# Moving maxima, spreads, normalisations, statistics and one gate within a two-layer cross-attention kernel

## The diff under test

In the first layer's steps 0 to 3, TensorE issues unit 2 of the next step's maxima right behind unit 1, ahead of the second part of the weighting and of score unit 2. In the cross attention, the fourth spread of the inverse denominators goes from the end of quad 1 to quad 2, behind the product with V; the turn of row tile 2 of quad 0 goes ahead of the scores of tile 2; in quad 2 the last output piece goes behind the turns. VectorE follows: in quad 1 the first normalisation and the read of that turn move forward, the third normalisation goes from the end of quad 1 into quad 2 behind the first maxima, the fourth behind the second maxima, and the reads of the last turns go ahead of the inverses and of the last residual. The statistics of a piece are taken right behind its residual, and only their aggregation stays at the end. In the last stage ScalarE does the third gate ahead of the copy of the last weighted quad.

```diff
--- before.py
+++ after.py
@@ -644,14 +644,13 @@
                 else:
                     hold(HOLD0, bank(("turn0", 0))[:, 1, :])
                 scores0(n, 0, 1)
-                maxima0(n + 1, 1)
+                maxima0(n + 1, 1, 2)
                 if n > 0:
                     weigh0(n - 1, 1)
                 else:
                     pe.wait_ge(full_done, 6)
                     hold(HOLD0, PV)
                 scores0(n, 2)
-                maxima0(n + 1, 2)
                 scores0(n, 3)
                 maxima0(n + 1, 3)
                 scores0(n, 4)
@@ -1103,11 +1102,14 @@
                     scores_q(c, 1)
                     if c >= 2:
                         weigh_q(c - 2)
+                    if c == 2:
+                        spread_inverse(1, 3)
                     turn_q(c - 1, 0, 1)
                     if c + 1 < QUADS:
                         key_features(c + 1)
                     if c == 1:
                         spread_inverse(1, 0)
+                        turn_q(0, 2)
                     if c == 2:
                         piece_out(1, 1, 0)
                     if c == 3:
@@ -1115,7 +1117,8 @@
                     if c == 5:
                         piece_out(2, 0, 0)
                     scores_q(c, 2)
-                    turn_q(c - 1, 2)
+                    if c > 1:
+                        turn_q(c - 1, 2)
                     if c == 1:
                         spread_inverse(1, 1)
                     if c == 2:
@@ -1124,14 +1127,13 @@
                     if c == 5:
                         piece_out(2, 0, 1)
                     scores_q(c, 3)
+                    turn_q(c - 1, 3, 4)
                     if c == 2:
                         piece_out(1, 1, 3)
-                    turn_q(c - 1, 3, 4)
                     if c == 6:
                         turn3(3, 0)
                     if c == 1:
                         spread_inverse(1, 2)
-                        spread_inverse(1, 3)
                     if c == 5:
                         piece_out(2, 0, 2)
                         piece_out(2, 0, 3)
@@ -1736,8 +1738,8 @@
             gate(0)
             weighted_q(QUADS - 2)
             gate(1)
+            gate(2)
             weighted_q(QUADS - 1)
-            gate(2)
             gate(3)
             act.preload_act_table_set(exp_ln)
             root_last(0)
@@ -1837,6 +1839,12 @@
                 for t in range(count):
                     ins = dve.bn_stats(st6[:, s + t, :], src[:, first + t, :])
                 link(ins)
+                variances(n, b, part)
+
+            def variances(n, b, part=None):
+
+                first, count = rows_of(b, part)
+                s = first % TB
                 for t in range(count):
                     ins = dve.bn_aggr(mv[:, s + t, :], st6[:, s + t, :])
                 link(ins)
@@ -2018,9 +2026,11 @@
                 dve.wait_ge(bias_done[n], b + 1)
                 x = X[:, TB * b + t, :]
                 dve.tensor_tensor(x, bank(("o", n, b, t))[:, 0, 0:D], x, ALU.add).then_inc(o_read[n], 1)
+                dve.wait_ge(o_read[n], count)
+                ins = dve.bn_stats(st6[:, t, :], x)
                 if t == TB - 1:
-                    dve.wait_ge(o_read[n], count)
-                    statistics(n + 1, X, b)
+                    link(ins)
+                    variances(n + 1, b)
 
             def self_attention():
 
@@ -2092,23 +2102,28 @@
                             inverse_q(c - 1, 3)
                         maxima_q(c, 0)
                     if c == 2:
+                        normalise(1, 2)
+                    maxima_q(c, 1)
+                    if c == 2:
                         normalise(1, 3)
-                    maxima_q(c, 1)
                     read_turn(c - 1, 0, 1)
                     inverse_q(c, 0)
+                    if c == 1:
+                        normalise(1, 0)
                     if c + 1 < QUADS:
                         key_features(c + 1)
                     if c == 7:
                         trailing_features(3, 0)
                     if c == 1:
-                        normalise(1, 0)
+                        read_turn(0, 2)
                     if c == 2:
                         residual_piece(1, 1, 0)
                     if c == 5:
                         residual_piece(2, 0, 0)
                     maxima_q(c, 2)
                     inverse_q(c, 1)
-                    read_turn(c - 1, 2)
+                    if c > 1:
+                        read_turn(c - 1, 2)
                     if c == 2:
                         residual_piece(1, 1, 1)
                         residual_piece(1, 1, 2)
@@ -2119,13 +2134,11 @@
                     maxima_q(c, 3)
                     if c == 1:
                         normalise(1, 1)
+                    read_turn(c - 1, 3, 4)
+                    inverse_q(c, 2)
                     if c == 2:
-                        inverse_q(c, 2)
+                        inverse_q(c, 3)
                         residual_piece(1, 1, 3)
-                    read_turn(c - 1, 3, 4)
-                    if c == 1:
-                        normalise(1, 2)
-                    inverse_q(c, 3 if c == 2 else 2)
                     if c == 5:
                         residual_piece(2, 0, 2)
                         inverse_q(c, 3)
```

## What the kernel has to compute

```python
# layer 0, 16 heads of 8
q, k, v = x @ Wq + bq, ctx @ Wk + bk, ctx @ Wv + bv
out = softmax(q k^T * 8**-0.5) v @ Wo + bo
x = x + out + gelu(ln(out) @ W1 + b1) @ W2 + b2
# layer 1, 16 heads of 64
x = attn(ln(x), ln(x)) + x            # self attention, 512 keys
x = attn(ln(x), ctx) + x              # cross attention, 154 keys
a, gate = split(ln(x) @ Wp + bp)
return a * gelu(gate) @ Wf + bf + x
```

## Baseline

| | us |
|---|---|
| median of 3 runs | 436.43 |
| lowest, highest | 435.84, 436.69 |
| the profiled execution's own time | 436.55 |
| its span | 434.7 |
| TensorE matmul busy | 416.4 (96%) |
| VectorE busy | 269.5 (62%) |
| ScalarE busy | 246.9 (57%) |
| GpSimd busy | 228.4 (53%) |

### Profiler output for the unedited kernel

The page is one execution under the profiler, slowest core; times in us unless marked ns, Lnnn a source line. Parts: engine busy times, 40 slices in busy tenths (PEclk is TensorE's granted clock), DMA queues, the critical chain, the costliest instruction groups (busy, mean ns, idle before and its releaser), DMA issues.

```text
span 434.7 us, 7112 instructions
## 1 busy us (share of the span) xinstructions
PE 416.4 (96%) x2652; PEld 278.1 (64%) x2652; DVE 269.5 (62%) x502; ACT 246.9 (57%) x547; POOL 228.4 (53%) x245
## 2 busy tenths in 40 slices
PE   8999999999999999999999999999889899999897
PEld 5644664576655766565666586555669667766597
DVE  2676836686884667557766745804965665566354
ACT  3855465565558465565565506647743777486333
POOL 5688101037884699346664547667332746566010
PEclk9999999999999999999999999999999999999999
DMA  7700000000000100000000100002001000000001
GB/s 240 248 2 2 2 2 0 2 0 2 0 2 1 38 2 0 2 0 2 0 2 0 50 8 32 2 0 75 0 2 48 2 0 2 2 1 2 0 2 48
DMA packets 8145, 8.89 MB, mean 20 GB/s; under 512 B 560, under 2 KB 6384, under 8 KB 8112
## 3 DMA queue, kind: packets, MB, share of 16 engines
q1 hardware_dynamic: 8112, 8.45, 6.2%
HBM read 7.92 MB, written 0.52 MB: 19 GB/s over the span
## 4 chain that ended last, share of the span: by engine, by line
PE 81%; DVE 11%; ACT 4%; issue 2%; POOL 1%; POOLq 0%
PE PV L813 13%; PE ST L782 11%; PE ST L401 6%; PE M L759 4%; PE ST L784 4%; PE ST L859 2%; ACT PT L1579 2%; PE ST L933 2%; PE ST L735 2%; DVE maxw L1983 2%; PE DEN L827 2%; PE ST L905 2%; PE ST L961 2%; PE ST L737 2%; PE M L846 2%
## 5 line engine op out<-in xcount | busy, mean ns | idle before, releaser
L1941 DVE TENSOR_REDUCE maxw<-M 128x1 f32<-128x512 f32 x128 | 83.8, 688 | 35.1 <-PE M L759 34.7
L1361 POOL TENSOR_TENSOR psums<-psums,PT 128x1024 f32<-128x1024 f32 x32 | 76.5, 2390 | 2.5
L1357 POOL TENSOR_TENSOR psums<-PT 128x1024 f32<-128x1024 f32 x16 | 38.2, 2388 | 74.0 <-ACT PT L1532 73.8
L782 PE MATMUL ST<-R 64*128 64x512 f32 x384 | 71.8, 400 | 0.5 <-DVE R L1977 0.5
L813 PE MATMUL PV<-PT,V 128*64 128x512 f32 x256 | 58.7, 599 | 0.0
L1380 POOL TENSOR_TENSOR PT<-PT,maxw 128x512 f32<-128x512 f32 x32 | 34.6, 1082 | 44.7 <-DVE maxw L1990 44.7
L782 PEld LDWEIGHTS ST<-R 64*128 64x128 f32 x384 | 46.5, 184 | 17.2 <-issue 11.5
L759 PE MATMUL M<-R 64*128 64x512 f32 x128 | 55.8, 447 | 0.0
L1579 ACT ACTIVATE PT<-ST,maxw 128x154 f32<-128x154 f32 x96 | 36.0, 394 | 19.8 <-DVE maxw L1983 19.6
L1532 ACT ACTIVATE PT<-ST 128x512 f32<-128x512 f32 x64 | 34.5, 595 | 9.6 <-PE ST L784 9.4
L813 PEld LDWEIGHTS PV<-PT,V 128*64 128x64 f32 x256 | 16.9, 136 | 35.3 <-issue 35.2
(11 more groups left out here) (310 smaller groups left out, 889.9 us busy)
## 6 DMA issues: line engine op xcount, KB each, us to landing
Wo<-in_wo SPq DMA_DIRECT2D x2, 512.0 KB, 6.4
xnT<-in_xT SPq DMA_DIRECT2D x2, 256.0 KB, 3.2
psums<-in_sel SPq DMA_DIRECT2D x1, 512.0 KB, 6.4
X<-in_x SPq DMA_DIRECT2D x1, 512.0 KB, 7.7
w<-in_w SPq DMA_DIRECT2D x2, 256.0 KB, 7.9
PT<-in_wq SPq DMA_DIRECT2D x1, 512.0 KB, 8.5
PT<-in_wk SPq DMA_DIRECT2D x1, 512.0 KB, 8.6
PT<-in_wv SPq DMA_DIRECT2D x1, 512.0 KB, 7.8
```

What stands on the lines that cost most here:

```text
L782: return pe.matmul(u[:, h, :], R[head(h), g % 3, part_k, 1, k], R[head(h), g % 3, part_q, 0, :], start=(n == 0), stop=False)
L1357: ins = pool.tensor_tensor(u, p[:, 0], p[:, 1], ALU.add)
L1361: ins = pool.tensor_tensor(u, u, p[:, c], ALU.add)
L1941: dve.tensor_reduce(maxw[:, g % 2, 0, at:at + 1], take()[:, :], AX, ALU.max, negate=True).then_inc(m_free, 1)
```

## On the chip

Run time went down by 1.1%.

The changed kernel takes 431.66 us (median of 3 runs, 430.97 to 431.77) against 436.43 us. The ratio is 0.9889 with a 95% interval of 0.9875 to 0.9902, so it is 4.8 us faster.

The account below looks back on a forecast made before the run. TensorE was taken to bound the kernel, with only waits to go. Last stage -1.0 us, first layer -0.8 and quads -1.7 made -3.5 us in all: 433.0 us, range 431.3 to 434.9.

Parts of the forecast that it names:

- That only waits go and no work: Whole kernel: TensorE waits for VectorE or GpSimd in a chain; moved instructions have the same work, so only waits can go.
- Last stage: Output product waits 1.02 us for the third product of gate and value; with the gate ahead, -1.0 us, nothing absorbing it.
- First layer: VectorE's 0.65 us idle ahead of the second unit of maxima goes; 0.2 us counted for each of four steps: -0.8 us.
- First product with V: Quads: product waits 0.94 us for the fourth normalisation, now later; its spread now stands behind that product, so 0.4 us counted.
- Second product with V: Quads: product waits 0.54 us for the read of a turn that stood behind the statistics; all of that should go.
- Layer norm's turn: Quads: turn waits 0.74 us for GpSimd, which gets the last inverse about two microseconds earlier; all of it should go.
- The rival: Cross attention: output pieces and reads wait 1.22 us for the fourth normalisation, adding 2.4 us: 437.9 us; chance of slower 0.05.

## Looking back

### Why the prediction had the direction and most of the places, and put the gain too low

The prediction gave 433.0 us with a range of 431.3 to 434.9, that is 3.5 us of gain; the kernel takes 431.66 us, 4.8 us less than before. The cause of the outcome: TensorE bounds the kernel, at five places what it waited for now comes earlier, and no later wait took back more than about 0.1 us of any. Between starts on TensorE in the traces, the gains are 1.36 us in the first layer, 1.21 us at the first product with V in quads 1 and 2, 0.60 us at the second one, 0.61 us at the layer norm's turn, and 1.18 us in the last stage: 4.96 us, where the prediction had counted 0.8, 0.4, 0.54, 0.74 and 1.0.

That the range held the time is in part luck. Its two reasons, half of some gains lost and another waiting place opening, lead to more than 433.0 us only; for the side on which the kernel came out it gave none.

- **That only waits go and no work: right for TensorE.** Its busy time is 416.4 us before and 415.5 after, with the same 2652 matmuls, and the stretch from quad 4 to the last quad, where nothing was changed, measures 56.82 us before and 56.78 after. VectorE is busy 2.1 us longer, which no distance on TensorE shows.
- **Last stage, said to give 1.0 us because the output product waits for the third gate: right.** With this edit alone the kernel took 435.02 us against 436.27, and the output product started 4.38 us after the last product with V in place of 5.56. The 0.16 us above the wait of 1.02 is overlap: with nothing to wait for, the product starts 0.16 us before the modelled end of the one ahead of it.
- **First layer, said to give 0.2 us in each of four steps: the term was mis-sized.** The prediction held that the product of the third unit of maxima stays bound to TensorE's work, so that VectorE's 0.65 us of idle time ahead of the second unit are mostly moved to the third. VectorE does wait there, but only 0.27 us, where 0.45 had been allowed. The other 0.38 us are saved (turns of the maxima 4.90 us apart, before 5.28; 0.44 us in the first step, 0.22 in the last of the four). With this edit alone the kernel took 434.61 us against 436.28, and the stretch up to the cross attention's second quad shrank by 1.32 us.
- **First product with V, said to give 0.4 us: the largest miss, measured at 1.21 us.** The step that failed is that only the fourth spread of the inverse denominators and the fourth normalisation counted. With these and the third normalisation put back, 0.62 us were lost. The other half was not seen: the first normalisation was moved into a time in which VectorE idled 0.95 us for ScalarE's key features. With it, the turn of row tile 2 and the read of that turn put back, 0.63 us were lost. The wait at the product became longer (1.27 us after 0.94), so its length alone misleads: a spread had been moved past the waiting product, and the wait ended earlier.
- **Second product with V, said to gain 0.54 us because the read of a turn stood behind the statistics: right in size (0.60 us), and the read's place was what counted.** Splitting the statistics over the pieces was part of the change, yet with whole statistics and the new order of reads no distance moved by more than 0.06 us.
- **Layer norm's turn, said to gain all of its 0.74 us wait because GpSimd gets its last inverse earlier: right in kind, 0.61 us in size.** The inverse does come 2.25 us earlier, counted from the first output piece. Behind it GpSimd now waits 0.26 us for ScalarE's part of the layer norm, and the turn still waits 0.15 us for GpSimd. With the statistics whole and the last reads, turns and inverses in their old order, both this wait (0.72 us) and that of the second product with V (0.54 us) came back and the kernel took 432.67 us.
- **The rival, that the output pieces and the reads would wait for the fourth normalisation and the kernel take 437.9 us: did not come about.** VectorE's first read of a turn does come later, 1.34 us after the turn's start in place of 0.69, but TensorE waits for it nowhere, and the first output piece starts with no wait ahead of it.

The two halves of 0.6 us at the first product with V are shown by distances in one trace each. The times of the two runs that put one half back, 431.54 us (spread and late normalisations) and 431.42 us (turn, read and first normalisation), do not show them, since their intervals reach 0.6 to 0.7 us to either side.

### What to carry to other kernels

When several small waits go at once, lay a few shared instructions of the bounding engine beside each other in both traces and take the distances: over stretches of 4 to 57 us they repeated within 0.05 us here, where the medians of 4 runs could not tell 0.6 us. When an instruction is moved past a waiting one, judge by when the wait ends and not by its length, and look on the other engine for idle time that the move fills. Of a bundle of edits, expect some to be worth nothing, as taking the statistics by piece was.

### What the runs showed of the hardware that was not expected

The start differs between executions by more than some of the parts measured here. The first turn of maxima started between 18.34 and 19.56 us in the eight traces, although the instructions up to there are the same. Most of it arises in the first four query products (eight records of 128x512), which took 3.60 us in one and 4.71 us in another execution; here are that of the kernel with only the first layer's edit and that of the changed kernel with the statistics taken whole:

```profile
4.89 3.60 PE L413 MATMUL ST<-xnT,V 128*128 128x512 f32 x8
```

```profile
5.12 4.71 PE L413 MATMUL ST<-xnT,V 128*128 128x512 f32 x8
```

The single records show TensorE at half of its later rate at first. In the execution with 3.60 us all eight start 0.43 us apart. That with 4.71 us has 0.98 and 0.85 us between the first three, and 0.43 us from the fourth on:

```profile
5.12 1.19 PE L413 MATMUL ST<-xnT,V 128*128 128x512 f32 x1
6.10 1.06 PE L413 MATMUL ST<-xnT,V 128*128 128x512 f32 x1
6.95 0.72 PE L413 MATMUL ST<-xnT,V 128*128 128x512 f32 x1
7.51 0.59 PE L413 MATMUL ST<-xnT,V 128*128 128x512 f32 x1
7.94 0.59 PE L413 MATMUL ST<-xnT,V 128*128 128x512 f32 x1
```

The 128x256 products ahead of them, which TensorE does back to back from 1.3 us on, start 0.43 us apart from the second on in all eight traces but for the last of them in one. When they come again, in the kernel before at 13.34 us, they start 0.21 us apart. The load of the DMA engines does not part the two: in the kernel before they are busy to 0.92 in the slow stretch (4.9 to 6.5 us) and to 0.95 in the fast one behind it (6.5 to 9.1 us). So what differs most between executions is the moment at which the rate doubles.

The granted clock in the profile reads 1.00, its upper level of 2.4 GHz, in these stretches of all traces, so the record does not show that moment; that the slow stretch runs at the lower level, 1.2 GHz, is read from the factor of two alone. The Trainium skill, in "TensorE: Matmul & The Clock Gate" (Part 1: The HAM clock gate), says that the engine starts at its lower clock until activity releases it, and that this moment differs between runs. The distances between starts agree with it (0.85 and then 0.43 us), the recorded clock of 1.00 does not.
